# The weight tables of the gated feed-forward: placed in the second attention's query ring and loaded one stage earlier

### What does this kernel compute?

```python
def _L1_ffn_ref(hidden_states, gate_weight, w_gate, w_up, w_down, ws_gate, ws_up, ws_down):
    ...
    x = hidden_states.reshape(-1, h)
    shared_out = _swiglu(x, ws_gate, ws_up, ws_down)
    logits = x.astype(jnp.float32) @ gate_weight.astype(jnp.float32).T
    scores = jax.nn.sigmoid(logits)
    topk_w, topk_idx = jax.lax.top_k(scores, TOP_K)
    if TOP_K > 1 and NORM_TOPK:
        topk_w = topk_w / (topk_w.sum(-1, keepdims=True) + 1e-20)
    topk_w = topk_w * SCALE
    onehot = jax.nn.one_hot(topk_idx, E, dtype=topk_w.dtype)
    combine = jnp.einsum('tk,tke->te', topk_w, onehot)
    g = jnp.einsum('th,eih->tei', x, w_gate)
    u = jnp.einsum('th,eih->tei', x, w_up)
    hmid = jax.nn.silu(g) * u
    y = jnp.einsum('tei,ehi->teh', hmid, w_down)
    routed_out = jnp.einsum('te,teh->th', combine, y)
    out = (routed_out + shared_out).reshape(b, s, h)
    return out
...
    x = x + 0.5 * _L1_ffn_ref(_layernorm(x, axis=-1), L1_ffn_gate_weight, L1_ffn_w_gate, L1_ffn_w_up, L1_ffn_w_down, L1_ffn_ws_gate, L1_ffn_ws_up, L1_ffn_ws_down)
    x = x + _L1_attn_ref(_layernorm(x, axis=-1), L1_attn_Wq1, L1_attn_Wk1, L1_attn_Wq2, L1_attn_Wk2, L1_attn_Wv, L1_attn_Wo, L1_attn_bo)
    x = x + 0.5 * _L1_ffn_ref(_layernorm(x, axis=-1), L1_ffn_gate_weight, L1_ffn_w_gate, L1_ffn_w_up, L1_ffn_w_down, L1_ffn_ws_gate, L1_ffn_ws_up, L1_ffn_ws_down)
```

### What was edited?

The attention's ring of queries is now allocated ahead of all blocks of layers 0 to 2, and the three tables are views of its first place, of a quarter of its 32 KB per partition, so `ffn1` has no tables of its own. `moe0_1` issues the three loads after its last expert's loads, and its TensorE waits for them after its last expert. `att1` overwrites the place with queries; when its last group that reads this place is done, its DMA stream issues the loads again and waits for them. `ffn1` issues no loads and has no wait for them.

```diff
@@ def moe_capacity(..., products=None, follow=None, later=None):
+        later_loaded = sem("next_weights_loaded") if later else None
...
                     load_slots(2 * k + i + 2, i)
                     sp.wait_ge(o_psum, 2 * k + i + 1)
                     load_weights(2 * k + i + 2, i)
+            if later:
+                later.load(sp, later_loaded)
             for i in range(2):
                 sp.wait_ge(stored[i], 16 * nt * (E // 2))
...
                 (output if e == E - 2 else last_output)(e, e % 2)
+            if later:
+                pe.wait_ge(later_loaded, 48)
             if products:
...
+FFN_CHUNKS = 5
+
+
+class GatedWeights:
+
+    def __init__(self, g, queries):
+        self.g, at = g, FFN_CHUNKS * P
+        room = queries[:, 0, :, :, :].rearrange("p s j t -> p (s j t)").bitcast(F32)
+        self.wg, self.wu = room[:, 0:at], room[:, at:2 * at]
+        self.wd = room[:, 2 * at:3 * at].rearrange("p (c d) -> p c d", d=D)
+
+    def load(self, sp, loaded):
+        a = self.g.a
+        sp.dma_start(self.wg, a["l1_gate_w"]).then_inc(loaded, 16)
+        sp.dma_start(self.wu, a["l1_up_w"]).then_inc(loaded, 16)
+        sp.dma_start(self.wd, a["l1_down_w"].rearrange("(c p) d -> p c d", p=P)).then_inc(loaded, 16)
+
+
+def ffn1(g, name, weights, gate=None, prefetch=None, fill=()):
...
-        loaded = sem("weights_loaded")
-        wg_sb, wu_sb = sb("wg", [P, wide]), sb("wu", [P, wide])
-        wd_sb = sb("wd", [P, chunks, D])
+        wg_sb, wu_sb, wd_sb = weights.wg, weights.wu, weights.wd
...
         def _(sp):
-            sp.dma_start(wg_sb[:], a["l1_gate_w"]).then_inc(loaded, 16)
-            sp.dma_start(wu_sb[:], a["l1_up_w"]).then_inc(loaded, 16)
-            sp.dma_start(wd_sb[:], a["l1_down_w"].rearrange("(c p) d -> p c d", p=P)).then_inc(loaded, 16)
             if prefetch:
                 prefetch.load(sp)
...
         def _(pe):
-            pe.wait_ge(loaded, 48)
...
@@ def attention(..., begun=None, queries=None, later=None):
-            q_op, k_op = sb("queries", [P, RING, 2, GH, T], BF16), sb("keys", [P, RING, 2, GH, T], BF16)
+            q_op, k_op = queries, sb("keys", [P, RING, 2, GH, T], BF16)
+            later_loaded = sem("next_weights_loaded")
...
                 if split and q == 0 and 1 <= b + 1 < B:
                     write_terms(b + 1)
+            if later:
+                sp.wait_ge(cols_psum, 2 * X * (NG - RING + 1))
+                later.load(sp, later_loaded)
+                sp.wait_ge(later_loaded, 48)
             for k in range(2):
                 sp.wait_ge(max_loaded[k], 16 * max_loads * (NG // 2))
...
@@ def program(nc, a, out, wanted=range(12)):
-    with nc.sbuf_tensor("products2", [P, 2, 4 * D], F32) as products:
+    with ExitStack() as held:
+        products = held.enter_context(nc.sbuf_tensor("products2", [P, 2, 4 * D], F32))
+        queries1 = held.enter_context(nc.sbuf_tensor("att1_queries", [P, RING, 2, GH, T], BF16))
+        gated = GatedWeights(g, queries1)
...
-                mixture("moe0_1", "l0", second, B - 1, gate=gate[1], products=ExpertProducts(g, ctx, "products2", products))
+                mixture("moe0_1", "l0", second, B - 1, gate=gate[1], products=ExpertProducts(g, ctx, "products2", products),
+                        later=gated)
...
-            ffn1(g, "ffn1_0", prefetch=weights)
-            attention(g, "att1", 1, weights, gate[1])
-        ffn1(g, "ffn1_1", gate[2], fill=(2, 3))
+            ffn1(g, "ffn1_0", gated, prefetch=weights)
+            attention(g, "att1", 1, weights, gate[1], queries=queries1, later=gated)
+        ffn1(g, "ffn1_1", gated, gate[2], fill=(2, 3))
```

More of the change, by code:

```diff
@@ L499, in moe_capacity @@
 def moe_capacity(g, name, routing, routed, w1, b1, w2, b2, last=False, twice=False, gate=None, beside=None, prefetch=None,
-                 products=None, follow=None):
+                 products=None, follow=None, later=None):
     nc = g.nc
@@ L824, in _ @@
                         follow.low(pool)
-def ffn1(g, name, gate=None, prefetch=None, fill=()):
+FFN_CHUNKS = 5
[11 more added lines that the diff above has]
+def ffn1(g, name, weights, gate=None, prefetch=None, fill=()):
     nc, a = g.nc, g.a
-    routed, chunks = 4, 5
-    wide = chunks * P
+    routed, chunks = 4, FFN_CHUNKS
     with ExitStack() as ctx:
@@ L1605, in first_operands, with attention @@
             self.write_side(sp, 0, side, slice(GROUP_ROWS, P), self.written)
-def attention(g, name, kind, weights, gate, bias=None, routing=None, begun=None):
+def attention(g, name, kind, weights, gate, bias=None, routing=None, begun=None, queries=None, later=None):
     nc, a = g.nc, g.a
```

### What does the profiler show before the change?

One profiled execution on the slowest core, in us unless ns is written; L12 is line 12 of the kernel. 1 busy time (PEld: TensorE's weight loads), 2 busy tenths in 40 slices (PEclk: granted clock), 3 DMA queues, 4 the chain that ended last, 5 costly groups with the idle time before them and its releaser, 6 DMA issues. The chain is left out here.

```text
span 1643.1 us, 25471 instructions
## 1 busy us (share of the span) xinstructions
PE 1221.0 (74%) x9193; PEld 706.5 (43%) x9201; DVE 843.6 (51%) x2201; ACT 615.9 (37%) x1253; POOL 509.0 (31%) x567
## 2 busy tenths in 40 slices
PE   2664899994877848999995976681682799997194
PEld 2442555552655525555552542441461133333173
DVE  5015656642034557667643557783015888893102
ACT  1221444452322224655552223230233377675041
POOL 5452022112230056666200013035473121102543
PEclk9985999997897978999997988785795599999597
DMA  9432422103421026655506500002233212200334
GB/s 203 109 89 68 101 70 66 42 19 113 134 69 34 1 67 187 180 166 165 164 2 85 69 7 1 1 0 88 80 102 104 78 34 66 69 27 10 90 112 120
DMA packets 146340, 130.90 MB, mean 80 GB/s; under 512 B 19343, under 2 KB 129827, under 8 KB 146224
## 3 DMA queue, kind: packets, MB, share of 16 engines
q1 hardware_dynamic: 128480, 108.81, 24.7%
q10 hardware_dynamic: 11088, 8.70, 2.4%
q0 software_dynamic: 6656, 11.88, 2.2%
HBM read 81.86 MB, written 48.37 MB: 79 GB/s over the span
## 5 line engine op out<-in xcount | busy, mean ns | idle before, releaser
L2163 DVE TENSOR_REDUCE att_maxima<-psum 128x2 f32<-128x1024 f32 (+3 forms) x384 | 355.1, 950 | 167.9 <-PE psum L1814 77.1
L2047 ACT ACTIVATE att_probs<-psum 128x512 f32<-128x512 f32 (+1 forms) x640 | 320.5, 554 | 261.0 <-PE psum L1849 106.6
L102 POOL TENSOR_TENSOR rstd<-var_eps,neg_half 128x4 f32<-128x4 f32 x44 | 45.0, 1022 | 589.2 <-DVE var_eps L93 589.2
L806 POOL DMA_INDIRECT returned<-moe_out,moe_slot_tokens x112 | 107.8, 963 | 154.5 <-DVE moe_out L767 124.7
L1829 PE MATMUL psum<-att_queries,att_keys 50*128 50x512 bf16 (+3 forms) x512 | 126.0, 353 | 20.4 <-ACT att_probs L2047 13.5
L166 PE MATMUL psum<-ident,normalised_rows 128*128 128x128 f32 x192 | 44.1, 374 | 128.3 <-DVE normalised_rows L111 99.2
L687 ACT ACTIVATE moe_hidden<-psum,moe_b 128x320 f32<-128x320 f32 (+1 forms) x128 | 77.7, 607 | 134.0 <-PE psum L618 133.3
L625 PE MATMUL psum<-moe_w,moe_hidden 128*128 128x128 f32 (+1 forms) x784 | 109.5, 286 | 0.0
L618 PE MATMUL psum<-moe_slot_columns,moe_w 128*128 128x320 f32 (+1 forms) x256 | 104.7, 556 | 2.9 <-ACT moe_slot_columns L682 2.9
L1789 PE MATMUL psum<-att_keys,att_queries 48*128 48x512 bf16 (+3 forms) x512 | 93.9, 378 | 15.3 <-DVE att_maxima L2163 15.2
L625 PEld LDWEIGHTS psum<-moe_w,moe_hidden 128*128 128x128 f32 (+1 forms) x784 | 91.1, 183 | 14.8 <-issue 7.2
(11 more groups left out here) (256 smaller groups left out, 2208.8 us busy)
## 6 DMA issues: line engine op xcount, KB each, us to landing
score_terms<-att_parts SPq DMA_DIRECT2D x44, 384.0 KB, 2.9
moe_w<-l_w SPq DMA_DIRECT2D x64, 256.0 KB, 3.0
moe_back<-returned SPq DMA_DIRECT2D x24, 256.0 KB, 4.3
att_queries<-score_terms SPq DMA_DIRECT2D x64, 96.0 KB
att_keys<-score_terms SPq DMA_DIRECT2D x64, 96.0 KB
att_queries<-score_terms SPq DMA_DIRECT2D x16, 384.0 KB, 4.2
att_keys<-score_terms SPq DMA_DIRECT2D x16, 384.0 KB, 5.3
dispatched<-untaken SPq DMA_DIRECT2D x2, 2064.0 KB, 29.1
```

The costliest lines, as they stand in the source:

```text
L806: nc.gpsimd.indirect_dma_start(out=g.returned[0:choices * TOKENS, :], out_offset=IndirectOffsetOnAxis(ap=slot_token[e % 2][0:m, t:t + 1], ...
L2047: nc.scalar.activation(probs[:, G % 2, 2 * p + r, unit_at[u]:unit_at[u] + w], g.psum[:, cols_bank + r, 0:w], ACT.Exp).then_inc(probs_ready, 1)
L2163: ins = nc.vector.tensor_reduce(maxima[:, G % 2, t, 2 * p:2 * p + 2], g.psum[:, rows_bank(k):rows_bank(k) + 2, c0:c0 + w], axis=AX, op=ALU ...
```

### How fast was the old version?

| | |
|---|---|
| time, median of three runs | 1661.19 us (1659.45 to 1664.3) |
| profiled execution | 1644.76 us, span 1643.1 us |
| granted clock of TensorE, mean | 0.865 |
| PE busy | 1221.0 us (74%), 9193 matmuls |
| PEld busy | 706.5 us (43%) |
| DVE busy | 843.6 us (51%) |
| ACT busy | 615.9 us (37%) |
| POOL busy | 509.0 us (31%) |
| DMA | 130.90 MB, mean 80 GB/s |

### What happened to the run time?

Change in run time: -0.37%.

The changed kernel took 1655.55 us (median of 16, 1645.03 to 1658.97) beside 1661.01 us of the kernel before (median of 16). The ratio is 0.9963, 95% interval 0.9947 to 0.9979: 6.1 us less (3.5 to 8.8), faster by a little over 0.3%.

What follows compares the result with a forecast made beforehand. TensorE's table waits bound the start of each gated feed-forward, then VectorE's routing would. Gains of 3.1 and 5.0 us sum to 8.1, less about 1 us for the clock: 1654.0 us, range 1649.5 to 1659.5.

Steps and rivals of the forecast that it cites:

- The wait was the gain: Start of each gated feed-forward: the change removes TensorE's two waits for its tables, 15.0 us, not all of which comes back.
- Only the part up to VectorE's routing comes back: Turning of the routing weights: it starts once VectorE's routing is ready, 3.1 us sooner in the first stage, 5.0 in the second.
- TensorE's first two units: First gated feed-forward: started near 501.6, the two units need at most 5.6 us and end near 507.2, ahead of VectorE.
- that term: Both gated feed-forwards: the earlier turning gives 8.1 us of the 15.0; the rest becomes a wait for VectorE's routing.
- The clock's cost: Units after TensorE's earlier start: idling again for VectorE may bring back the low clock, about 1 us taken off.
- The loads elsewhere cost little: Mixture's last experts: extra loads should cost little; slower mixture or attention ends were part of the slower case, chance 0.06.

### Why was the prediction right in its direction and bound, with terms mis-sized?

**The wait was the gain.** The prediction said that taking TensorE's 15.0 us of waiting for the tables away would make the kernel faster; the kernel took 6.1 us less (3.5 to 8.8). That is the main cause, and it is shown from both sides: with the tables at the new place but loaded and waited for in their own stage, the wait was 15.4 us and the time 1.0022 of before (0.9998 to 1.0045); with the loads one stage earlier no wait for a table was left, and from the sigmoid's table load, with which the stage begins, to the hidden product of the fifth unit of work, behind the turning, the two stages took 18.72 and 18.47 us instead of 20.66 and 22.54, together 6.0 us less.

Those 6.0 us are read from one profile of each kernel, and the pair lies a little high: three profiles of kernels that load in their own stage average 19.9 and 21.8 us there, which makes the gain 4.6 us. They differ in when the tables land (TensorE starts 5.0 to 5.7 us into the first stage and 6.4 to 7.6 us into the second) and in when the granted clock rises during the first products. Both gains lie in the interval of the times. From the fifth unit to VectorE's last sum into the rows the first stage took 56.2 to 57.8 us over seven profiles and the second 58.0 to 59.3, without order by the change; at that last sum the first pair still shows 5.5 us less over both stages.

**Only the part up to VectorE's routing comes back.** The prediction put the turning of the routing weights directly behind VectorE's last routing operation, about 8.1 us into both stages. It came there at 8.07 us, 0.06 us behind that operation, and five casts more of VectorE moved it by 1.31 us in the changed kernel and not at all in the kernel before. So of 15.0 us of waiting some 6 never could come back: they were spent beside work that takes as long. One step on the way was wrong without effect: TensorE's first two units were to need at most 5.6 us, counted up to the first weight load of the turning, which is issued before the last product ends. They took 6.7 and 6.5 us, mostly at the low clock, and still ended ahead of VectorE.

**The size of that term hangs on the profile and on where one counts.** The sum gave 8.1 us, counted from the weight load ahead of the turning. Before, that load was issued 0.43 us ahead of the turning's first matmul; after, both start together. From matmul to matmul the shift is 3.53 + 5.40 = 8.9 us, and that is what arrived when the clock was kept up: 17.15 us in both stages, 3.51 + 5.39 us less than before. Against the average of the three profiles with the wait the same shift is 7.5 us.

**The clock's cost was named, but put too low.** The prediction took about 1 us off for a clock that falls again when TensorE starts earlier and then idles for VectorE. The granted clock did fall again, to 0.50, behind a stretch of 3.01 us with 0.63 us of work: TensorE waited for VectorE, turned half the weights and waited for ScalarE's copy of them. Two matmuls, read by nobody, put into these two waits kept the clock at 1.00 and brought the fifth unit 1.57 + 1.32 = 2.9 us forward, so the term is 2.9 us. The Trainium skill, "TensorE: Matmul & The Clock Gate", section "Loop structure matters more than you think", says that matmuls with a long DMA wait ahead of each run at the low rate. This trace agrees for the tables' wait (0.50 in the 5.58 us without a matmul, 0.55 over the products behind it), and shows the same behind waits for VectorE and ScalarE of 1.29 and 1.10 us with a short burst between them. On this pair of profiles the two misses, 0.8 us too little and 1.9 us too much, partly cancel: 7.2 us were forecast, and 6.0 us came in the stages, 6.1 in the times. That the forecast lies so near is in part luck.

**The loads elsewhere cost little.** Beside the mixture's last experts they held up a scatter, so that VectorE waited 0.5 to 1.1 us for it, and 3.03 us with two sets of loads; but the mixture's tail (from its last expert's output products to the next layer's weight products) took 3.5 to 4.4 us without early loads and 3.6 to 4.5 us with them. The attention took 288.3 to 295.8 us in three profiles without early loads and 291.5 to 294.6 us in four with them, means of 291.1 and 292.8. No cost is shown there, and one of a microsecond or two is not excluded by these lengths; the loads were issued 38 us before the stage's end.

### What carries over to other kernels?

A wait that a trace shows is worth at most what the next wait behind it leaves: find which other engine's work ends next, and count how far the first matmul behind both waits can move, not the wait's own length. When a wait is taken out ahead of a short burst of products that must then wait for another engine, look at the granted clock behind that new gap, since it can take back a third of the gain (2.9 of 8.9 us here); idle-time products whose results nobody reads kept it up here at no cost to the turning. Loads moved into a neighbouring stage should be judged by that stage's tail over several profiles, since one pair can show a microsecond of chance.

### What did the runs show of the hardware that was not expected?

The low clock came back after gaps of little more than a microsecond: in the first stage TensorE stood for 1.29 us, worked for 0.6 us and stood for 1.10 us, and the next 3.15 us ran at 0.50, though it had been at full clock when the gaps began. Before the change only the second of these gaps was there (1.10 us, behind products and half the turning without a pause), and the clock stayed at 1.00. With the gaps filled it stayed at 1.00 too, with 1.13 and 0.40 us of waiting left. Whether the idle time alone does it is not shown: the work between the two gaps is the turning, and the fillers put another kind of product there while they shorten the gaps.

Five more casts of VectorE put the turning off by 1.31 us in both stages and lengthened the gap ahead of it from 1.29 to 3.51 us in one and from 1.56 to 2.86 us in the other; the fifth unit came 1.41 us later in the one and 2.56 us in the other. So a delay there cost up to twice its length, and not in proportion to the gap.

The landing of the same three tables, 960 KB loaded as a stage begins, varied: TensorE's wait for them was 15.0, 15.4 and 13.5 us over three profiles.
